# A decoder block in int8 on eight cores: contexts loaded ahead of the weights, reciprocals of tile pairs, two maxima of h, and h rounded on ScalarE

## Chip, cores and metric

One Trainium2 chip, eight cores, one program on all of them. Each core holds 128 of the 1,024 tokens and streams the same weights from HBM. No data goes between cores. The metric is the device time of the slowest core in microseconds.

In the profile PE is TensorE, PEld its weight loads, ACT ScalarE, DVE VectorE, POOL GpSimd, SP SyncE. The kernel uses SP for all loads; a DMA of SP is an instruction of that queue.

## What is computed

For a token row x (1,024 wide), a context of 1,024 x 1,024 and three weight matrices with an inner width of 2,752:

```python
q1 = fake_quant(layernorm(x), s1, z1); q2 = fake_quant(ctx, s2, z2)   # uint8, fixed scales
x  = x + q1 @ q2
y  = layernorm(x); y = y * rsqrt(mean(y*y) + 1e-6) * rmsnorm_weight
q, s     = round(y / s), max|y| / 127                    # one scale for each token
Wgq, wsg = round(Wg / wsg), max|Wg| per row / 127        # so for Wu and Wd
gate, up = q @ Wgq.T * s * wsg, q @ Wuq.T * s * wsu
h        = silu(gate) * up
q2, s2   = round(h / s2), max|h| / 127                   # one scale for each token
out      = x + q2 @ Wdq.T * s2 * wsd
```

The weights arrive in float32 and are quantized on the chip, so each weight tile needs a maximum, a reciprocal, a rounding, a transpose and an emptying of PSUM ahead of its matmuls.

## The kernel before

The program writes out the order on each engine by hand; engines meet at semaphores.

**Loads.** Gate and up weights come as 22 tiles of 128 rows x 2 x 1,024 (1 MB; the last is half), tile i into slot i modulo 6 (`w_slots` and two slots in the space of `wdT`). The context comes as four pairs of 1 MB (`w_words<-ctx`), the down weights as eight tiles of 1.4 MB (`w_words<-w_down`), the last in four parts. SP issues params, x, then a weight tile and a context pair in turn, four times, and then the other weight tiles. From tile 6 on a load waits until POOL has rounded the tile six places ahead, since it goes into the same slot (L234). The loads of down weights wait until matmuls are done with the words that they overwrite (L250).

**One weight tile** passes DVE (maximum of each row over gate and up, L489, and its reciprocal, L492), POOL (rounding to int8 in two halves, L288), PE (eight transposes of int8 pairs, L669) and ACT (emptying of PSUM into bfloat16, L335, `empty_w`).

**Attention.** ACT rounds each of eight context blocks (L349), POOL takes off the centre (L280), PE multiplies (`attend`, L717): two matmuls for the column sums, two for the product. Then DVE adds the product to x (L542), ACT makes a column term (L403), DVE adds it (L546), and a chain of small steps on DVE and ACT leads to the scale of q; ACT rounds q (L414), PE turns it, ACT empties it.

`W_BEFORE_Q` says how many tiles PE turns, and ACT empties, ahead of q: six. Ahead of the chain of x DVE takes the maxima of five tiles.

**Gate and up.** The 22 tiles make six chunks of 512 columns (the last has 192), four tiles each (`PER`). For a chunk PE multiplies eight blocks for the gate and eight for the up part, spread behind the turning of the next chunk's tiles. The weight scales, which stand in columns, are turned into rows by PE (`fill_rows`, L697) and read by ACT (L362). For chunks 0 to 2 (`POOL_GATES`) ACT copies the gate (L357) and POOL multiplies it by the scales (L295), for the others DVE does both at once (L502). ACT does the silu (L378), POOL multiplies by the up scales (L301), DVE makes h (L510) and takes the maximum of each chunk of h (L515).

POOL's gate product of chunk c stands in its queue behind the rounding of tile 4c + 8.

**Down.** For each of eight tiles DVE takes the maximum (L580), joins it with the floor (L585) and inverts it (L589), POOL rounds it in two parts of 1,536 and 1,216 columns (L308), PE turns them, ACT empties them (L335). The scale of h comes from the six maxima (L593 to L595); DVE rounds the first 1,536 columns of h (L598), ACT the other 1,216 (L439), PE turns them (`turn_q2`), ACT empties them. Then PE multiplies (L755), and DVE scales and adds x (L607, L610).

Of the kernel before, what the change touches and what calls it, by code (L numbers as in the profile page):

```python
# [33 lines left out]
def build_program(D, SK, I):  # L34
# [18 lines left out]
    W_BEFORE_Q = 6  # L53
# [25 lines left out]
    with ExitStack() as ctx:  # L79
# [39 lines left out]
        h_max = sb("h_max", [P, NCH], F32)  # L119
# [110 lines left out]
        def _(sp):  # L230
# [34 lines left out]
        def _(pool):  # L265
# [45 lines left out]
            for b in range(KS // 2):  # L311
                finish_ctx(2 * b)
                finish_ctx(2 * b + 1)
                round_w(b)
            for i in range(KS // 2, IT):
# [15 lines left out]
        def _(act):  # L331
# [47 lines left out]

            act.wait_ge(cst_made, 1)  # L380
# [5 lines left out]
            nc.scalar.activation(ln_t[:, 1:2], ln_t[:, 0:1], ACT.Sqrt).then_inc(ln1_root, 1)  # L386
            act.wait_ge(ln1_step, 8)
            nc.scalar.activation(a_int, x_t[:, :], ACT.Identity, bias=ln_b[:, 0:1], scale=ln_a[:, 0:1]).then_inc(a_rounded, 1)
            act.wait_ge(prm_step, 9)
            round_ctx(0)  # L390
            empty(("a",), aT.rearrange("p (b e) t -> p b e t", e=2), DB, dt=U8, bias=-CENTRE)
            round_ctx(1)
            act.wait_ge(row_filled, 1)
            nc.scalar.activation(row_term[:, :], row_ps[:, 0:1], ACT.Copy, scale=cst[:, 8:9]).then_inc(row_read, 1)
            act.wait_ge(row_read, 1)
            nc.scalar.activation(x_t[:, :], x_t[:, :], ACT.Identity, bias=row_term[:, 0:1]).then_inc(row_added, 1)
            for b in range(1, KS // 2):
# [6 lines left out]
            empty_w(3)  # L404
# [6 lines left out]
            for i in range(4, W_BEFORE_Q):  # L411
                empty_w(i)
# [19 lines left out]
            for j in range(Q2_AFTER + 1):  # L432
# [6 lines left out]
            nc.scalar.activation(h_int[:, part_cols(1)], h[:, part_cols(1)], ACT.Copy, scale=m2[:, 1:2])\  # L439
                .then_inc(h_rounded[1], 1)  # L440
# [18 lines left out]
        def _(dve):  # L459
# [24 lines left out]
            def weights(i):  # L484
# [6 lines left out]
                dve.wait_ge(w_maxed, i + 1)  # L491
                nc.vector.reciprocal(w_inv[0:rows(i), i, :], w_amax[0:rows(i), i, :]).then_inc(w_coef, 1)  # L492
# [44 lines left out]
            for i in range(5):  # L537
                weights(i)
# [44 lines left out]
            def d_clamp(j):  # L583
                dve.wait_ge(d_maxed, j + 1)
                nc.vector.tensor_reduce(d_amax[:, j:j + 1], d_part[:, j, 0:2], AX_X, ALU.max).then_inc(d_clamped, 1)  # L585

            def d_invert(j):
                dve.wait_ge(d_clamped, j + 1)
                nc.vector.reciprocal(d_inv[:, j:j + 1], d_amax[:, j:j + 1]).then_inc(d_coef, 1)  # L589
# [51 lines left out]
            d_invert(LAST)  # L641
# [16 lines left out]
        def _(pe):  # L658
# [111 lines left out]
            for b in range(KS // 2):  # L770
                attend(2 * b)
                attend(2 * b + 1)
                if b < KS // 2 - 1:
                    turn_w(b)
            for i in range(KS // 2 - 1, W_BEFORE_Q):
# [62 lines left out]
```

## Time and profile before

| | |
|---|---|
| runs | 149.42 us median of 3 (148.96 to 149.88) |
| the profiled execution | 148.85 us; spans of the cores 142.1 to 145.8 us |
| busy share of the page's core | DVE 73%, ACT 66%, POOL 62%, PE 55% |
| DMA | 39.2 MB, mean 269 GB/s over the span |

The page shows one core, the queries below core 2, whose span is 145.8 us. A span runs from the first to the last instruction; the execution's own time has 3.05 us more around it.

A row of the timeline tells the start and length of an instruction (or of several alike, with their count), its engine and line, what it writes and reads, and in brackets how long its engine stood idle ahead of it and what ended that. Neighbouring rows of an engine can overlap by some 0.1 us, since an instruction's end is reported after the next has begun.

### The profile page before, as it was taken

The page shows a single profiled execution, that of the slowest core. Times are in us where ns is not written, and L with a number is a line of the kernel's source. Part 1 is how long each engine was busy: PE and PEld are TensorE (multiplying, and loading weights), DVE is VectorE, ACT ScalarE, POOL GpSimd, SP SyncE. Part 2 cuts the span into 40 slices and gives each one's busy share as a digit, 9 for nine tenths or more (in the row PEclk, how much of TensorE's full clock was granted, in tenths as well). Part 3 has the DMA queues.
Part 4 walks back from the last instruction along what each step waited for, and adds up shares of the span by engine and source line. Part 5 has one row for each costly group of instructions (what it writes and reads, how often), then busy time and mean ns, then how long its engine had stood idle before and what let it go on. Part 6 is the DMA issues. An engine that isn't in the chain of part 4 may idle for free.

```text
span 145.7 us, 2250 instructions; the slowest of 8 cores (142.1 to 145.8 us)
## 1 busy us (share of the span) xinstructions
PE 80.1 (55%) x655; PEld 52.0 (36%) x655; DVE 106.5 (73%) x130; ACT 96.1 (66%) x87; POOL 90.9 (62%) x90
## 2 busy tenths in 40 slices
PE   1301496483920027994666656759924057988571
PEld 1200132122410016542333333325423047877471
DVE  1067064150888999999398699589999799999492
ACT  4203957568677057499788798788426269699850
POOL 3000479494940488329999999996495866787500
PEclk9999999959595555799999999999985555899999
DMA  5699999999999999995799999999999999700012
GB/s 20 225 288 337 319 340 349 306 340 328 369 319 319 328 313 317 290 297 223 238 301 290 301 326 355 238 390 328 311 323 317 335 332 327 258 9 4 2 72 74
DMA packets 5995, 39.20 MB, mean 269 GB/s; under 512 B 800, under 2 KB 1056, under 8 KB 1824
## 3 DMA queue, kind: packets, MB, share of 16 engines
q1 hardware_dynamic: 5984, 39.07, 83.4%
q8 instruction: 5, 0.08, 0.2%
q14 instruction: 6, 0.05, 0.1%
HBM read 38.54 MB, written 0.52 MB: 268 GB/s over the span
## 4 chain that ended last, share of the span: by engine, by line
DMA 26%; PE 16%; DVE 15%; issue 14%; POOL 13%; ACT 10%; SPq 4%; DVEq 1%; POOLq 0%; ACTq 0%
DMA w_words<-ctx 18%; POOL w_int L288 10%; DMA w_slots<-w_gate_up 7%; ACT wdT L335 6%; PE tp L669 5%; PE y_acc L755 4%; DVE w_amax L489 3%; DVE d_part L580 2%; PE gu L738 2%; SPq L235 2%; DVE h L510 1%; POOL g_buf L301 1%; DVE wdT L651 1%; DVE w_slots L598 1%; PE y_acc L717 1%
## 5 line engine op out<-in xcount | busy, mean ns | idle before, releaser
L335 ACT ACTIVATE w_words<-tp 128x2048 bf16<-128x2048 int8 (+1 forms) x22 | 40.4, 1835 | 11.1 <-PE tp L669 10.8
L489 DVE TENSOR_REDUCE w_amax<-w_slots 128x2 f32<-128x2050 f32 (+1 forms) x16 | 36.6, 2287 | 13.4 <-DMA w_slots<-w_gate_up 13.2
L288 POOL TENSOR_SCALAR w_int<-w_slots,w_inv 128x1024 int8<-128x1024 f32 (+1 forms) x32 | 35.3, 1118 | 1.8 <-DVE w_inv L492 1.0
L669 PE MATMUL tp<-ident,w_int 128*128 128x128 f16 (+1 forms) x176 | 17.2, 232 | 23.5 <-POOL w_int L288 23.5
L308 POOL TENSOR_SCALAR w_slots<-w_words,d_inv 128x1216 int8<-128x1216 f32 (+1 forms) x15 | 22.4, 1500 | 8.8 <-DVE d_inv L589 4.8
L669 PEld LDWEIGHTS tp<-ident,w_int 128*128 128x128 f16 (+1 forms) x176 | 12.1, 105 | 33.7 <-issue 33.1
L580 DVE TENSOR_REDUCE d_part<-w_words 128x1 f32<-128x2752 f32 x7 | 21.1, 3014 | 0.0
L335 ACT ACTIVATE wdT<-tp 128x1536 bf16<-128x1536 int8 (+2 forms) x15 | 18.6, 1351 | 3.4 <-PE tp L669 3.4
L280 POOL TENSOR_SCALAR wdT<-wdT 128x1024 bf16<-128x1024 uint8 x8 | 8.3, 1043 | 19.3 <-ACT wdT L349 19.0
L288 POOL TENSOR_SCALAR w_int<-wdT,w_inv 128x1024 int8<-128x1024 f32 x12 | 13.3, 1118 | 8.0 <-DVE w_inv L492 8.0
L489 DVE TENSOR_REDUCE w_amax<-wdT 128x2 f32<-128x2050 f32 x6 | 13.7, 2288 | 4.6 <-DMA wdT<-w_gate_up 4.6
L349 ACT ACTIVATE wdT<-w_words,prm,cst 128x1024 uint8<-128x1024 f32 x8 | 9.6, 1233 | 7.7 <-DMA w_words<-ctx 7.7
L669 PE MATMUL tp<-ident,w_slots 128*128 128x128 f16 (+1 forms) x99 | 9.4, 258 | 8.1 <-DVE w_slots L598 7.0
L738 PE MATMUL gu<-w_words,qT 128*128 128x512 bf16 x48 | 13.0, 411 | 0.0
L362 ACT ACTIVATE w_rows<-row_ps 128x512 f32<-128x512 f32 (+3 forms) x15 | 8.1, 542 | 6.5 <-PE row_ps L697 4.0
L738 PE MATMUL y_acc<-w_words,qT 128*128 128x512 bf16 (+1 forms) x48 | 10.5, 354 | 3.0 <-DVE h L510 3.0
L755 PE MATMUL y_acc<-wdT,q2T 128*128 128x128 bf16 (+1 forms) x154 | 10.9, 232 | 1.5 <-ACT wdT L335 1.0
L717 PE MATMUL gu<-wdT,ones 128*128 128x512 bf16 x16 | 7.9, 597 | 6.6 <-POOL wdT L280 6.5
L669 PEld LDWEIGHTS tp<-ident,w_slots 128*128 128x128 f16 (+1 forms) x99 | 8.2, 122 | 8.7 <-issue 8.7
L755 PEld LDWEIGHTS y_acc<-wdT,q2T 128*128 128x128 bf16 (+1 forms) x154 | 9.8, 105 | 2.1 <-issue 2.1
L301 POOL TENSOR_TENSOR g_buf<-g_buf,w_rows 128x512 f32<-128x512 f32 (+1 forms) x6 | 6.9, 1154 | 2.7 <-ACT g_buf L378 2.7
L717 PE MATMUL y_acc<-wdT 128*128 128x512 bf16 x16 | 8.1, 608 | 0.0
(98 smaller groups left out, 103.3 us busy)
## 6 DMA issues: line engine op xcount, KB each, us to landing
w_slots<-w_gate_up SPq DMA_DIRECT2D x15, 1024.0 KB, 11.4
w_words<-w_down SPq DMA_DIRECT2D x7, 1376.0 KB, 19.2
wdT<-w_gate_up SPq DMA_DIRECT2D x6, 1024.0 KB, 11.4
w_words<-ctx SPq DMA_DIRECT2D x4, 1024.0 KB, 19.2
w_words<-w_down SPq DMA_DIRECT2D x4, 344.0 KB, 17.3
x_t<-x SPq DMA_DIRECT2D x1, 512.0 KB, 5.8
w_slots<-w_gate_up SPq DMA_DIRECT2D x1, 512.0 KB, 10.8
out<-yw SPq DMA_DIRECT2D x1, 256.0 KB, 2.0
```

What stands on the lines that cost most here:

```text
L280: pool.tensor_scalar(ctx_q[:, k, :], ctx_int[:, k % CI, :], -CENTRE, 1.0, ALU.add, ALU.mult)\
L288: pool.tensor_scalar(w_int[0:rows(i), i % WQ, n * D:(n + 1) * D], w_floats(i)[:, n * D:(n + 1) * D], w_inv[0:rows(i), i, n:n + 1], Q_MAX7, ...
L301: pool.tensor_tensor(g_buf[:, c % 2, 0:cols], g_buf[:, c % 2, 0:cols], w_rows[:, c % 2, 1, 0:cols], ALU.mult)\
L308: pool.tensor_scalar(d_int[:, j % 2, part_cols(g)], d_stage[j][:, part_cols(g)], d_inv[:, j:j + 1], Q_MAX7, ALU.mult, ALU.mult).then_inc(d ...
L335: nc.scalar.activation(dst, turned(n, blocks, width, dt), ACT.Copy, bias=bias).then_inc(tp_emptied, 1)
L349: nc.scalar.activation(ctx_int[:, k % CI, :], ctx_pair[k // 2][:, k % 2 * D:(k % 2 + 1) * D], ACT.Identity, bias=prm[:, 3:4], scale=cst[:, ...
L489: nc.vector.tensor_reduce(w_amax[0:rows(i), i, :], with_pads, AX_X, ALU.max, apply_absolute_value=True).then_inc(w_maxed, 1)
L580: nc.vector.tensor_reduce(d_part[:, j, 0:1], d_stage[j], AX_X, ALU.max, apply_absolute_value=True).then_inc(d_maxed, 1)
L669: last = nc.tensor.transpose(tp[0:cols, n % TPS, b * P:b * P + part], words[:, at:at + cols], ident16[0:part, 0:part])
L717: last = nc.tensor.matmul(acc[:, half, :], lhs, ctx_q[:, k, half * BANK:(half + 1) * BANK], start=(k == 0), stop=(k == KS - 1))
L738: ins = nc.tensor.matmul(gate_up[c][:, n, 0:cols], qT[:, k, :], wT[c][:, n, k, :], start=(k == 0), stop=(k == KD - 1))
L755: last = nc.tensor.matmul(y, q2T[0:pair_rows(k), k, :], wdT[0:pair_rows(k), k, j * P:(j + 1) * P], start=(k == 0), stop=(k == 2 * IB - 1))
```

## The change

It has four parts.

1. SP issues x first, then context pairs 0 and 1, weight tile 0, context pairs 2 and 3, and then weight tiles 1 to 21. Params are loaded from ACT's queue, ahead of everything that ACT does. `W_BEFORE_Q` is two: the queues of ACT, PE, POOL and DVE follow. DVE takes the maxima of two tiles ahead of the chain of x; POOL rounds tile 0 between the context blocks 3 and 4; PE turns tile 0 only behind all attention matmuls; ACT rounds context block 0 ahead of x's own rounding.
2. From tile 4 to tile 19 the reciprocals of two tiles are taken at once, behind the second one's maximum.
3. The maximum of h is taken in two pieces: chunks 0 to 3 at once, behind the maximum of down tile 2, and chunks 4 and 5 at once.
4. ACT rounds both parts of h.

```diff
-    W_BEFORE_Q = 6
+    W_BEFORE_Q = 2
...
-            sp.dma_start(prm[:, :], prm_d).then_inc(prm_in, 16)
             sp.dma_start(x_t[:, :], x_in_d).then_inc(x_in, 16)
-            for b in range(KS // 2):
-                load_w(b)
-                load_ctx(b)
-            for i in range(KS // 2, IT):
+            load_ctx(0)
+            load_ctx(1)
+            load_w(0)
+            load_ctx(2)
+            load_ctx(3)
+            for i in range(1, IT):
                 load_w(i)
...
+            act.dma_start(prm[:, :], prm_d).then_inc(prm_in, 16)
             act.wait_ge(cst_made, 1)
...
-                if r == (3 if c == 0 else 1):
+                if r == 1 and c >= 0:
                     read_up_rows(c)
...
-            nc.scalar.activation(h_int[:, part_cols(1)], h[:, part_cols(1)], ACT.Copy, scale=m2[:, 1:2])\
-                .then_inc(h_rounded[1], 1)
+            for g in range(len(parts)):
+                nc.scalar.activation(h_int[:, part_cols(g)], h[:, part_cols(g)], ACT.Copy, scale=m2[:, 1:2])\
+                    .then_inc(h_rounded[g], 1)
...
+            def w_invert(i0, i1):
+
+                dve.wait_ge(w_maxed, i1)
+                part = slice(0, rows(i1 - 1))
+                nc.vector.reciprocal(w_inv[part, i0:i1, :], w_amax[part, i0:i1, :]).then_inc(w_coef, i1 - i0)
...
-            for i in range(5):
-                weights(i)
+            for i in range(2):
+                w_max(i)
+                w_invert(i, i + 1)
...
-            for i in range(5, IT):
-                weights(i)
+            for i in range(2, IT):
+                w_max(i)
+                if i < PER or i >= IT - 2:
+                    w_invert(i, i + 1)
+                elif i % 2 == 1:
+                    w_invert(i - 1, i + 1)
...
             gate(NCH - 1)
             d_max(2)
-            d_clamp(2)
+            d_clamp(2, 3)
+            hidden_max(0, 0, NCH - 2)
+            d_invert(2, 3)
             hidden(NCH - 2)
-            d_invert(2)
-            hidden_max(NCH - 2)
             hidden(NCH - 1)
-            hidden_max(NCH - 1)
+            hidden_max(1, NCH - 2, NCH)
             hidden_scale()
```

In the rows of the program's order a row is the line in that version of the file, the operation, what it writes and reads, and the size written; x2 means twice in a row. First SP's queue, its first loads, before:

```order
L242 DMA prm<-params 128x12
L243 DMA x_t<-x 128x1024
L235 DMA w_slots<-w_gate_up 128x2048
L239 DMA w_words<-ctx 128x2048
L235 DMA w_slots<-w_gate_up 128x2048
```

and the same place now:

```order
L242 DMA x_t<-x 128x1024
L239 DMA w_words<-ctx 128x2048 x2
L235 DMA w_slots<-w_gate_up 128x2048
L239 DMA w_words<-ctx 128x2048 x2
L235 DMA w_slots<-w_gate_up 128x2048 x3
L235 DMA wdT<-w_gate_up 128x2048 x2
```

The last context pair has moved from the tenth place to the sixth, and one weight tile instead of four stands ahead of the last contexts. Second ACT's queue around the end of attention, before (`wdT<-w_words` is the rounding of a context block, `w_words<-tp` the emptying of a weight tile, `h<-gu` the column term, `wdT<-yw` the rounding of q, `qT<-tp` its emptying):

```order
L349 ACTIVATE wdT<-w_words,prm,cst 128x1024 x2
L335 ACTIVATE w_words<-tp 128x16x128
L403 ACTIVATE h<-gu,cst 128x1024
L335 ACTIVATE w_words<-tp 128x16x128
L406 ACTIVATE h,norm<-x_t,less_mean 128x1024
L409 ACTIVATE norm<-norm,cst 128x1
L335 ACTIVATE w_words<-tp 128x16x128 x2
L414 ACTIVATE wdT<-yw,q_scale 128x1024
L335 ACTIVATE qT<-tp 128x1024
```

and now:

```order
L350 ACTIVATE wdT<-w_words,prm,cst 128x1024 x4
L336 ACTIVATE w_words<-tp 128x16x128
L406 ACTIVATE h<-gu,cst 128x1024
L408 ACTIVATE h,norm<-x_t,less_mean 128x1024
L411 ACTIVATE norm<-norm,cst 128x1
L336 ACTIVATE w_words<-tp 128x16x128
L416 ACTIVATE wdT<-yw,q_scale 128x1024
L336 ACTIVATE qT<-tp 128x1024
```

Before the column term stood behind the emptying of tile 2 and ahead of that of tile 3, and q was rounded behind the emptyings of tiles 4 and 5. Now the emptying of tile 0 stands ahead of the column term and that of tile 1 ahead of q. Third DVE's queue between the maxima of down tiles 2 and 3 (`d_part<-w_words`), before:

```order
L580 TENSOR_REDUCE d_part<-w_words 128x1
L585 TENSOR_REDUCE d_amax<-d_part 128x1
L510 SCALAR_TENSOR_TENSOR h<-gu,s_act,g_buf 128x512
L589 RECIPROCAL d_inv<-d_amax 128x1
L515 TENSOR_REDUCE h_max<-h 128x1
L510 SCALAR_TENSOR_TENSOR h<-y_acc,s_act,g_buf 128x192
L515 TENSOR_REDUCE h_max<-h 128x1
L593 TENSOR_REDUCE m<-h_max 128x1
L594 TENSOR_SCALAR s<-m 128x1
L595 RECIPROCAL m<-s 128x1
L598 TENSOR_SCALAR w_slots<-h,m 128x1536
L580 TENSOR_REDUCE d_part<-w_words 128x1
```

and now:

```order
L591 TENSOR_REDUCE d_part<-w_words 128x1
L596 TENSOR_REDUCE d_amax<-d_part 128x1
L522 TENSOR_REDUCE h_max<-h 128x1
L600 RECIPROCAL d_inv<-d_amax 128x1
L517 SCALAR_TENSOR_TENSOR h<-gu,s_act,g_buf 128x512
L517 SCALAR_TENSOR_TENSOR h<-y_acc,s_act,g_buf 128x192
L522 TENSOR_REDUCE h_max<-h 128x1
L604 TENSOR_REDUCE m<-h_max 128x1
L605 TENSOR_SCALAR s<-m 128x1
L606 RECIPROCAL m<-s 128x1
L591 TENSOR_REDUCE d_part<-w_words 128x1
```

The rounding of h (L598) is gone from this queue; the maxima of chunks 4 and 5 have become one behind both pieces of h, and the first four chunks have theirs here, over 2,048 columns. The maximum of chunk 3, ahead of these rows, is gone too.

## Rows read from the trace of the kernel before

**Rows 1.** Windows: from:to length, busy us of each engine (instructions), PE clock, DMA share, GB/s

```profile
7.00:67.60 60.60, 27.27 (x154) 14.05 (x156) 41.31 (x49) 37.48 (x34) 31.69 (x30) 0.80 0.99 327
67.60:70.10 2.50, 1.57 (x14) 0.96 (x16) 1.55 (x2) 2.50 (x2) 2.50 (x4) 1.00 0.17 39
70.10:124.00 53.90, 31.81 (x246) 20.53 (x248) 45.97 (x48) 38.47 (x36) 44.44 (x38) 0.85 1.00 318
23.10:25.40 2.30, 2.05 (x8) 0.64 (x8) 1.55 (x1) 1.59 (x1) 2.21 (x3) 1.00 1.00 356
36.00:39.20 3.20, 3.12 (x8) 1.19 (x9) 2.46 (x2) 1.92 (x2) 3.09 (x3) 0.51 1.01 351
```

**Rows 2.** Timeline of SP's queue: start, length, issue

```profile
1.06 0.38 SPq L242 DMA_DIRECT2D prm<-params  x1
1.50 0.42 SPq L243 DMA_DIRECT2D x_t<-x  x1
...
67.69 0.33 SPq L235 DMA_DIRECT2D w_slots<-w_gate_up  x1
```

**Rows 3.** Timeline of ACT and POOL about the first gate product

```profile
63.35 0.60 ACT L357 ACTIVATE g_buf<-gu 128x512 f32<-128x512 f32 x1
...
64.16 1.27 POOL L295 TENSOR_TENSOR g_buf<-g_buf,w_rows 128x512 f32<-128x512 f32 x1 [4.69 <-ACT g_buf L357]
65.40 2.22 POOL L288 TENSOR_SCALAR w_int<-w_slots,w_inv 128x1024 int8<-128x1024 f32 x2
```

**Rows 4.** Timeline of DVE and ACT from x's arrival to q's scale

```profile
7.53 1.28 DVE L521 BATCH_NORM_STATS2 ln_stat<-x_t 128x6 f32<-128x512 f32 x2 [3.69 <-DMA x_t<-x]
...
23.85 2.29 DVE L489 TENSOR_REDUCE w_amax<-w_slots 128x2 f32<-128x2050 f32 x1 [3.52 <-DMA w_slots<-w_gate_up]
...
33.49 2.37 ACT L349 ACTIVATE wdT<-w_words,prm,cst 128x1024 uint8<-128x1024 f32 x2 [2.28 <-DMA w_words<-ctx]
...
38.90 1.21 ACT L403 ACTIVATE h<-gu,cst 128x1024 f32<-128x1024 f32 x1 [1.28 <-PE gu L717]
...
39.64 1.28 DVE L542 SCALAR_TENSOR_TENSOR x_t<-y_acc,cst,x_t 128x1024 f32<-128x1024 f32 x1 [0.72 <-PE y_acc L717]
...
40.00 1.88 ACT L335 ACTIVATE w_words<-tp 128x2048 bf16<-128x2048 int8 x1
...
41.10 1.54 DVE L546 SCALAR_TENSOR_TENSOR x_t<-x_t,h 128x1024 f32<-128x1024 f32 x1 [0.17 <-DVE x_t L542]
...
46.76 2.29 DVE L489 TENSOR_REDUCE w_amax<-wdT 128x2 f32<-128x2050 f32 x1
49.16 0.17 DVE L492 RECIPROCAL w_inv<-w_amax 128x2 f32<-128x2 f32 x1
49.26 2.29 DVE L489 TENSOR_REDUCE w_amax<-w_slots 128x2 f32<-128x2050 f32 x1
```

**Rows 5.** Timeline of DVE from the last weight tiles to the rounding of h

```profile
99.45 0.69 DVE L515 TENSOR_REDUCE h_max<-h 128x1 f32<-128x512 f32 x1
...
104.12 3.02 DVE L580 TENSOR_REDUCE d_part<-w_words 128x1 f32<-128x2752 f32 x1
...
114.54 0.42 DVE L510 SCALAR_TENSOR_TENSOR h<-y_acc,s_act,g_buf 128x192 f32<-128x192 f32 x1 [0.28 <-POOL g_buf L301]
115.06 0.35 DVE L515 TENSOR_REDUCE h_max<-h 128x1 f32<-128x192 f32 x1
...
116.32 1.71 DVE L598 TENSOR_SCALAR w_slots<-h,m 128x1536 int8<-128x1536 f32 x1
```

**Rows 6.** Timeline of ACT and PE in the tail

```profile
116.30 1.31 ACT L439 ACTIVATE w_slots<-h,m 128x1216 int8<-128x1216 f32 x1 [2.60 <-DVE m L595]
119.07 2.58 ACT L335 ACTIVATE q2T<-tp 128x1536 bf16<-128x1536 int8 x2 [1.45 <-PE tp L669]
...
124.98 12.47 ACT L335 ACTIVATE wdT<-tp 128x1536 bf16<-128x1536 int8 x10 [0.86 <-PE tp L669]
...
138.19 0.51 PE L697 MATMUL row_ps<-ident,d_amax 128*128 128x128 f32 x3 [1.42 <-ACT w_rows L362]
```

More of the change, by code:

```diff
@@ L309, in round_d @@
                                    ALU.mult, ALU.mult).then_inc(d_rounded if j < LAST else d_last_rounded[g], 1)
[L311 to L315, printed above, removed]
+            for k in range(KS):
+                if k == KS // 2:
+                    round_w(0)
+                finish_ctx(k)
+            for i in range(1, IT):
                 round_w(i)
@@ L410, in _ @@
                                  scale=(1.0 + RMS_EPS) / D).then_inc(ln2_root, 1)
-            for i in range(4, W_BEFORE_Q):
+            for i in range(1, W_BEFORE_Q):
                 empty_w(i)
@@ L420, in _ @@
                     silu(NCH - 3)
-                if i in (W_BEFORE_Q, (c + 1) * PER) and i != W_BEFORE_Q or i == W_BEFORE_Q:
+                if r == 0:
                     read_gate_rows(c)
-                if r == (3 if c == 0 else 1):
+                if r == 1 and c >= 0:
                     read_up_rows(c)
-                if r == 0 and c < NCH - 2 and c > 0:
+                if r == 0 and 0 < c < NCH - 2:
                     silu(c - 1)
-                if r == (3 if c == 0 else 2) and c < POOL_GATES:
+                if r == 2 and 0 <= c < POOL_GATES:
                     copy_gate(c)
@@ L482, in _, with w_max @@
             nc.vector.tensor_tensor(cst[:, 7:8], cst[:, 5:6], cst[:, 6:7], ALU.mult).then_inc(prm_step, 1)
-            def weights(i):
+            def w_max(i):
                 if i == 0:
@@ L571, in _ @@
                     hidden(c)
-                    hidden_max(c)
                 if c + 1 >= POOL_GATES and i % PER == 1:
@@ L581, in d_max, with d_clamp, d_invert @@
                                         apply_absolute_value=True).then_inc(d_maxed, 1)
[L583 to L589, printed above, removed]
+            def d_clamp(j0, j1):
+                dve.wait_ge(d_maxed, j1)
+                nc.vector.tensor_reduce(d_amax[:, j0:j1], d_part[:, j0:j1, 0:2], AX_X, ALU.max).then_inc(d_clamped, j1 - j0)
+            def d_invert(j0, j1):
+                dve.wait_ge(d_clamped, j1)
+                nc.vector.reciprocal(d_inv[:, j0:j1], d_amax[:, j0:j1]).then_inc(d_coef, j1 - j0)
             def hidden_scale():
-                dve.wait_ge(h_maxed, NCH)
+                dve.wait_ge(h_maxed, 2)
                 link(m2_step, nc.vector.tensor_reduce(m2[:, 0:1], h_max[:, :], AX_X, ALU.max))
@@ L769, in _ @@
             last.then_inc(row_filled, 1)
[L770 to L775, printed above, removed]
+            for k in range(KS):
+                attend(k)
+            for i in range(W_BEFORE_Q):
                 turn_w(i)
             turn(("q",), P, (q_rounded, 1, q_int.bitcast(F16), D // 2))
+            for i in range(W_BEFORE_Q, PER):
+                turn_w(i)
             for c in range(NCH - 1):
-                among = [i for i in chunk_tiles(c + 1) if i >= W_BEFORE_Q]
+                among = chunk_tiles(c + 1)
                 steps = [(n, k) for n in range(2) for k in range(KD)]
```

44 lines of the change are left out of this document (19 added, 25 removed).

## Prediction

> **What bounds the kernel now.** I read the busy time by stages first. From 7 to 67.6 us the 16 DMA engines are busy 0.99 of the time at 327 GB/s, from 70.1 to 124 us 1.00 at 318 GB/s, and between these two stretches lie 2.50 us with a share of 0.17 [rows 1]. So the loads are the bound until 124 us and a little beyond, with one hole in them, worth 2.50 x 0.83 = 2.1 us. What follows is a tail of dependent work.
>
> Second, who made the hole: the timeline of SP's queue has one weight load alone at 67.69, and the full rate is back at 70.1, so an issue into an empty queue takes up to 2.4 us to become data [rows 2]. This is tile 15; its slot is that of tile 9 (six slots), and SP waits for tile 9's rounding on POOL. POOL's timeline shows the cause: it stood 4.69 us idle before its gate product of chunk 0, waiting for ScalarE's copy of the gate, and rounded tile 9 only behind it, from 65.40 to 67.62 [rows 3]. Chunk 0 was late because q was late.
>
> Third, the tail, by the timelines of DVE and ACT. DVE's row for the maximum of tile 1 of the down weights, at 104.12 (T0 from here on), names no wait, and none of its rows from there to 116.32 waits for a load [rows 5]. ACT empties ten half tiles without a gap from 124.98 to 137.45, and PE's fill of the output scales at 138.19 waits for the ACT copy behind them [rows 6]. So the end hangs on ACT's queue, and that queue hangs on the moment when the scale of h is known (ACT's rounding of h, 116.30).
>
> **The start.** prm leaves SP's queue, so x is issued at 1.06 instead of 1.50 [rows 2]: all loads come 0.44 us earlier. Taken: -0.4 (between -0.44 and 0). prm now leaves from ACT's queue beside x; were it as late as x, the nine small constants would stand ahead of x's statistics on DVE. That lies beside the wait for the context and is bounded by 0 to +0.3.
>
> **Contexts first.** The tiles come every (23.85 - 7.53)/5 = 3.26 us behind x [rows 4]. Context pair 3 was the eighth megabyte after x (ACT starts on it at 33.49) and is now the fifth, which was in use at 23.85: 23.4 after the shift. From ACT's start on that pair to the first step of x1 on DVE it took 39.64 - 33.49 = 6.15 us, so this step comes at 29.5. Here the new order on ACT costs: tile 0 is emptied ahead of the column term, while before the column term came first (38.90) and the emptying (1.88 us, 40.00) after it. PE turns tile 0 only behind the last attention matmul, so ACT empties from 30.3 to 32.1 and makes the column term (1.21 us) until 33.3, and the second step of x1, 41.10 before, starts at 33.35 where it could have started at 31. From that step to the next weight maximum DVE takes 46.76 - 41.10 = 5.66 us [rows 4]: q is known at 39.0, 7.7 us earlier.
>
> DVE then has tiles 2, 3 and 4 still to do that it had done before: 2.49 us each (46.76 to 49.26), so it reaches tile 5 at about 46.3 against 46.76. Most of the 7.7 us is eaten by DVE's own backlog; what stays is that q itself, its turning and ACT's emptying are out of the way early.
>
> Is there a new hole? Tile 10 needs tile 4's slot. Tile 4's reciprocal now waits for tile 5's maximum (one for the pair): about 48.7, and POOL's two halves take 2.22 us from there [rows 3], so 51.0, and 53.4 with the 2.4 us of [rows 2]. The 14 loads up to tile 9 last until 7.1 + 14 x 3.26 = 52.7. That is a hole of 0.7 if PE does the last eight attention matmuls as before, in 3.12 us at a granted clock of 0.51 (the low level, 1.2 GHz), and none if it does them as the eight from 23.1 us, in 2.05 us at 1.00 (2.4 GHz) [rows 1], which brings q 1.1 us forward. Taken: +0.3, between 0 and +0.7.
>
> The old hole: a pair of maxima with its reciprocal takes DVE 4.7 us, so the pairs behind come at 53.4 and 58.0 and POOL ends tile 6 at 55.6 and tile 8 at 60.3. Chunk 0's matmuls can follow tiles 4 and 5 on PE. Its up scales follow tile 6; for them ACT now waits (tile 7's place before, tile 5's now), and behind them stand one emptying (1.88) and the copy of the gate (0.60 [rows 3]): with the fill on PE and its reading on ACT some 5 us behind POOL, so 60.6. POOL's gate product then waits 0 to 1 us instead of 4.69, tile 9 is rounded by 64.3 and tile 15 issued 3.4 us earlier than 67.69, while the loads would run dry at 67.6 - 0.4 = 67.2. With 2.4 us for the start of a load, the hole closes with 0.5 us to spare. Taken: -2.1 (between -2.1 and -1.0 if PE stays at the low level there).
>
> **Reciprocals of pairs.** Eight of 0.17 us (about 2.49 - 2.29 = 0.2 with what shows of their gaps) are spared; before the tail DVE waits for loads in any case, so this is 0 on the path. The price, a later release of the even tile's slot, is the hole of tile 10 counted above; the later slots have more than one load queued behind them.
>
> **Two maxima of h.** Ahead of T0 DVE loses the 0.69 us of chunk 2's maximum (99.45 [rows 5]), of which about 0.6 shows. Since T0 has no wait for a load but loads follow closely, I take -0.2 (0 to -0.6). Behind T0 three maxima go (0.69, 0.69 and 0.35, with gaps about 0.7 + 0.75 + 0.45 = 1.9) and two come: one over 2048 columns and one over 704. From 512 columns in 0.69 us and 2752 in 3.02 [rows 5] a column costs 1.04 ns, so they take 2.28 and 0.89, with gaps 3.3. But 0.28 us of the old time (114.54) was a wait for POOL that is now covered. So the scale of h comes 3.3 - 1.9 - 0.3 = 1.1 us later against T0: three maxima that lay in or ahead of DVE's waits for loads now stand in the tail.
>
> **h rounded on ScalarE.** DVE loses 1.71 us (116.32), so its later maxima come 1.71 - 1.1 = 0.6 us earlier. ACT rounds both parts: 1536 columns by 1.31 x 1536/1216 = 1.65 us, then 1216 in 1.31. Before it rounded one part, waited 1.45 us for PE and emptied q2 from 119.07, 2.77 us after its start [rows 6]. Now its own two roundings end 2.9 us after the start, and PE has turned the first part by then: +0.1. Together with the +1.1, less 0.2 because ACT's first part is a little quicker than DVE's was, ACT's queue stands +1.0 later against T0, and since its ten half tiles have no gap, the end stands +1.0 later too (between -0.6, if DVE sets it, and +1.4).
>
> **The sum.** -0.4 + 0.3 - 2.1 - 0.2 + 1.0 = -1.4 us. The profiled execution took 148.85 us, 3.05 more than its span of 145.8; that gives 147.45. The median of the runs, 149.42, is 0.57 above it: 148.0 on that scale.
>
> **Rivals.** *A: the hole stays.* If the gate copy of chunk 0 is late for another reason (PE at the low level, ACT held by the up scales that it now waits for at tile 5), the 2.1 us are not won: -0.4 - 0.2 + 1.0 = +0.4, so 149.8. For it: the closing has 0.5 us of room. Against it: POOL alone was ready 4.69 us before the gate was.
>
> *B: DVE sets the tail.* Then taking the rounding from it counts: -0.4 + 0.3 - 2.1 - 0.2 - 0.6 = -3.0, so 146.4. For it: no row of DVE behind T0 waits for a load [rows 5]. Against it: ACT has no gap from 124.98 to 137.45 [rows 6]. The Trainium skill (Perfetto Trace Analysis, Optimizing Scalar/DVE Operations) advises to move work from a saturated DVE to ScalarE; by that rule this rival is the outcome. The trace of before disagrees, because ScalarE's queue is full in the same stretch.
>
> *C: slower.* The slots of tiles 2 to 5 now hang on q's chain on DVE, since only two tiles are measured ahead of it. Each us by which that chain starts later than 33.35 is a us of hole ahead of tile 8 or 10, where before five tiles were measured early. The kernel gets slower by 1% from 2.9 us of such a delay on (-1.4 + 2.9 = +1.5); a context pair that lands one place later (3.26 us) would do it. With 4 us: 149.42 - 1.4 + 4 = 152.0. Against it: five megabytes have landed by 23.85 in the trace.
>
> **Chances.** Forecast (-0.6 to -2.2 us) 0.50, A 0.22, B 0.17, C 0.11. About 1% is what a measurement of this kernel can tell from no change; it lies at 147.93, inside the forecast. Faster: B and somewhat under 2/3 of the forecast, 0.17 + 0.30 = 0.47. The same: the rest of the forecast and A, 0.20 + 0.22 = 0.42. Slower: C, 0.11. The range reaches from most of B to A with its bounds, 146.2 to 150.0; the forecast's own is 147.2 to 148.8.
>
> **What would show it.** The hole: DMA share 0.95 or more from 60 to 75 us, and the slot load of tile 15 issued by 65. The start: x issued at about 1.1. q: the second step of x1 near 33.4, behind ACT's emptying and column term. The tail: ACT's first rounding of h starts 13.2 us after T0 instead of 12.2, its emptying of ten half tiles still without a gap, the end about 1 us farther from T0. Wrong it would be if a stretch with a low DMA share stands ahead of 60 us, or if ACT shows gaps among its last half tiles.

## The result, and the profile after

Both kernels ran 20 times in turn on one chip. The changed kernel took 147.95 us in the median (147.26 to 150.53), the kernel before 148.99 us (148.26 to 150.25): a ratio of 0.9929, 95% interval 0.9904 to 0.9954. That is a gain of 0.7%, inside 1%, so by the bound of the prediction it belongs to "the same", on its faster side. Ratios here and below go by executions in the faster of two states that the program shows, and of the profiles below only those of e8 and e9 fell in the slower one. The profiled execution took 147.34 us, its spans 141.7 to 145.2 us; the page and the rows below show core 7, whose span is 145.2.

The windows after, with the columns of [rows 1], show that the hole is gone:

```profile
7.00:60.00 53.00, 26.82 (x155) 14.37 (x156) 35.31 (x49) 34.26 (x31) 28.88 (x27) 0.81 0.99 315
60.00:75.00 15.00, 9.92 (x63) 5.33 (x61) 10.84 (x8) 12.41 (x11) 12.30 (x12) 0.89 1.01 332
75.00:124.00 49.00, 28.65 (x221) 18.40 (x221) 42.29 (x41) 34.05 (x32) 37.17 (x32) 0.80 1.00 324
...
44.00:49.00 5.00, 1.23 (x9) 0.78 (x10) 4.90 (x4) 3.28 (x2) 2.51 (x4) 0.50 0.92 275
```

From 60 to 75 us the DMA share is 1.01, where 2.50 us at 0.17 lay before [rows 1]. Ahead of that the rate is lower, 315 against 327 GB/s, and a shallow dip (0.92, so 0.4 us of 5) lies at 44 to 49 us on this core.

Why the hole closed, by the timelines of SP, POOL and DVE (start, length):

```profile
62.78 0.33 SPq L235 DMA_DIRECT2D w_slots<-w_gate_up  x1
...
59.25 1.27 POOL L296 TENSOR_TENSOR g_buf<-g_buf,w_rows 128x512 f32<-128x512 f32 x1
60.50 2.21 POOL L289 TENSOR_SCALAR w_int<-w_slots,w_inv 128x1024 int8<-128x1024 f32 x2
...
32.35 1.23 DVE L554 SCALAR_TENSOR_TENSOR x_t<-x_t,h 128x1024 f32<-128x1024 f32 x1 [1.80 <-ACT h L406]
```

The gate product has no wait in brackets, where POOL stood 4.69 us [rows 3]; tile 9 is rounded by 62.71 and tile 15 issued at 62.78 instead of 67.69 [rows 2]. The second step of x1 stands at 32.35 instead of 41.10 [rows 4].

The start, by the timelines of SP, ACT and DVE:

```profile
1.05 0.38 SPq L242 DMA_DIRECT2D x_t<-x  x1
...
1.06 0.40 ACTq L381 DMA_DIRECT2D prm<-params  x1
...
7.50 0.16 DVE L473 RECIPROCAL cst<-prm 128x1 f32<-128x1 f32 x1 [6.30 <-DMA prm<-params]
...
8.45 1.29 DVE L528 BATCH_NORM_STATS2 ln_stat<-x_t 128x6 f32<-128x512 f32 x2
```

x is issued 0.45 us earlier, but params, 6 KB from ACT's queue, come as late as x itself, and on this core x's statistics begin at 8.45 (7.53 on core 2 before [rows 4]).

The tail, by the timelines of DVE and ACT:

```profile
102.09 3.02 DVE L591 TENSOR_REDUCE d_part<-w_words 128x1 f32<-128x2752 f32 x1
...
110.03 2.29 DVE L522 TENSOR_REDUCE h_max<-h 128x1 f32<-128x2048 f32 x1
...
113.46 0.89 DVE L522 TENSOR_REDUCE h_max<-h 128x1 f32<-128x704 f32 x1
...
137.13 0.75 DVE L614 SCALAR_TENSOR_TENSOR yw<-y_acc,s,w_rows 128x512 f32<-128x512 f32 x1 [3.16 <-ACT w_rows L363]
...
142.51 0.29 DVE L617 TENSOR_TENSOR yw<-yw,x_t 128x128 f32<-128x128 f32 x1
...
115.23 2.77 ACT L442 ACTIVATE w_slots<-h,m 128x1536 int8<-128x1536 f32 x2 [4.49 <-DVE m L606]
117.91 2.56 ACT L336 ACTIVATE q2T<-tp 128x1536 bf16<-128x1536 int8 x2
120.36 2.58 ACT L336 ACTIVATE wdT<-tp 128x1536 bf16<-128x1536 int8 x2
124.06 12.47 ACT L336 ACTIVATE wdT<-tp 128x1536 bf16<-128x1536 int8 x10 [1.13 <-PE tp L675]
```

T0 is 102.09 (104.12 before). The first rounding of h starts 115.23 - 102.09 = 13.14 us behind it, 12.18 before. ACT's ten half tiles again have no gap, and DVE waits 3.16 us for ACT.

### The profile page after: what moved, and what is told of

It is laid out like the page before. It is cut to its first block, busy times and chain, and to the rows that moved or that the text cites. A ratio compares the mean times of both kernels' runs of the same rounds, so it can differ in the third digit from the quotient of the medians.

```text
span 145.1 us, 2219 instructions; the slowest of 8 cores (141.7 to 145.2 us)
## 1 busy us (share of the span) xinstructions
PE 78.7 (54%) x649; PEld 52.5 (36%) x655; DVE 102.6 (71%) x117; ACT 97.1 (67%) x88; POOL 90.4 (62%) x90
## 4 chain that ended last, share of the span: by engine, by line
DMA 31%; DVE 19%; issue 17%; PE 11%; POOL 8%; ACT 8%; SPq 2%; DVEq 1%; POOLq 0%; ACTq 0%
DMA w_words<-ctx 14%; DMA w_words<-w_down 9%; DVE w_amax L492 8%; DMA w_slots<-w_gate_up 8%; POOL w_int L289 7%; PE y_acc L761 6%; DVE d_part L591 4%; PE tp L675 3%; ACT wdT L336 3%; ACT w_slots L442 2%; ACT q2T L336 2%; SPq L235 1%; SPq L239 1%; PE row_ps L703 1%; DVE yw L560 1%
## 5 line engine op out<-in xcount | busy, mean ns | idle before, releaser
L675 PE MATMUL tp<-ident,w_int 128*128 128x128 f16 (+1 forms) x176 | 17.9, 234 | 24.4 <-POOL w_int L289 24.2
L309 POOL TENSOR_SCALAR w_slots<-w_words,d_inv 128x1216 int8<-128x1216 f32 (+1 forms) x15 | 21.7, 1458 | 7.8 <-PE tp L675 4.7
L761 PE MATMUL y_acc<-wdT,q2T 128*128 128x128 bf16 (+1 forms) x154 | 11.6, 240 | 2.1 <-ACT wdT L336 1.5
L761 PEld LDWEIGHTS y_acc<-wdT,q2T 128*128 128x128 bf16 (+1 forms) x154 | 10.6, 110 | 2.8 <-issue 2.8
L744 PE MATMUL y_acc<-w_words,qT 128*128 128x512 bf16 (+1 forms) x46 | 10.0, 352 | 2.7 <-DVE h L517 1.6
L703 PE MATMUL row_ps<-ident,w_amax 128*128 128x128 f32 (+1 forms) x44 | 8.1, 303 | 0.2 <-issue 0.2
L675 PE MATMUL tp<-ident,wdT 128*128 128x128 f16 x8 | 1.2, 301 | 11.4 <-ACT wdT L416 6.7
```

Source lines behind the costliest of these rows:

```text
L309: pool.tensor_scalar(d_int[:, j % 2, part_cols(g)], d_stage[j][:, part_cols(g)], d_inv[:, j:j + 1], Q_MAX7, ALU.mult, ALU.mult).then_inc(d ...
L675: last = nc.tensor.transpose(tp[0:cols, n % TPS, b * P:b * P + part], words[:, at:at + cols], ident16[0:part, 0:part])
L703: last = nc.tensor.transpose(row_ps[:, b * P:b * P + part], column.to_broadcast([part, P]), ident32[0:part, 0:part])
L744: ins = nc.tensor.matmul(gate_up[c][:, n, 0:cols], qT[:, k, :], wT[c][:, n, k, :], start=(k == 0), stop=(k == KD - 1))
L761: last = nc.tensor.matmul(y, q2T[0:pair_rows(k), k, :], wdT[0:pair_rows(k), k, j * P:(j + 1) * P], start=(k == 0), stop=(k == 2 * IB - 1))
```

## The experiments

Each ratio below is to the kernel before on the same chip. The table has means over the eight cores of one profiled execution, read on each core from rows like those just shown: the start of the second maximum of down weights over 2,752 columns (T0), the first start of a rounding of h, the end of DVE's last row, and the span.

| run | T0 | h rounded, behind T0 | DVE's end, behind T0 | span's end, behind DVE's | ratio |
|---|---|---|---|---|---|
| before, first chip | 103.01 | 12.03 | 39.52 | 2.03 | 1 |
| changed, first chip | 100.47 | 13.15 | 40.89 | 2.47 | 0.9929 |
| e1 tail alone | 101.62 | 13.23 | 41.02 | 2.00 | 1.0031 |
| e2 tail undone | 100.12 | 11.96 | 39.27 | 2.47 | 0.9892 |
| e3 six maxima | 99.99 | 11.94 | 39.62 | 2.47 | 0.9922 |
| e4 params first | 99.24 | 13.14 | 40.72 | 2.03 | 0.9897 |
| before | 101.64 | 11.90 | 39.42 | 2.04 | 0.9997 |
| changed | 98.99 | 13.15 | 40.84 | 2.46 | 0.9939 |
| e5 single reciprocals | 98.49 | 13.24 | 40.92 | 2.59 | 0.9897 |
| e6 column term first | 98.97 | 13.14 | 40.80 | 2.51 | 0.9880 |
| e7 start kept, tail of before | 99.90 | 11.89 | 39.18 | 2.07 | 0.9788 |
| e8 half tile behind the rounding | 99.72 | 11.93 | 41.19 | 2.02 | 0.9930 |
| e9 as e8, first part on DVE | 100.16 | 11.96 | 39.83 | 1.99 | 0.9826 |
| e10 half tile ahead of it, PE reordered | 99.97 | 11.96 | 38.40 | 1.99 | 0.9746 |

e1 to e4 ran on one chip, the next four on a second, e7 to e9 on a third, e10 on a fourth. The kernel before has T0 at 103.01 and at 101.64 on two chips, so T0 is compared on one chip only.

**The tail alone and the tail undone.** e1 is the kernel before with parts 3 and 4 of the change:

```diff
-                    hidden_max(c)
...
+            hidden_max(0, 0, NCH - 2)
...
+            hidden_max(1, NCH - 2, NCH)
...
-                nc.vector.tensor_scalar(h_int[:, part_cols(0)], h[:, part_cols(0)], m2[:, 1:2], None, ALU.mult)\
```

> The kernel before with two of the four parts alone: two maxima of h, and h rounded on ScalarE. Loads, order and reciprocals are those of before. My theory (ScalarE's queue sets the end of the tail, and it starts when the scale of h is known): T0, DVE's maximum of the second down tile, about 0.2 us earlier, the first rounding of h 13.2 us after T0 instead of 12.0 to 12.2, the end 40.6 to 41 us after T0 instead of 39.5; time +0.9 to +1.2 us, ratio 1.006 to 1.008. Rival (DVE sets the tail, so a freed DVE counts): time -0.6 us, ratio 0.996.

Measured: 1.0031, interval 0.9988 to 1.0074, 41.02 us from T0 to DVE's end: no gain, as the theory had it, but a smaller loss, which this interval does not tell from none. e2 is the changed kernel with this taken back; e3 takes back only the two maxima and leaves both roundings on ACT:

> The changed kernel with the tail of before: six maxima of h, one for each chunk, and DVE rounding the first part of h. Loads first and pairs of reciprocals stay. My theory: T0 as in the changed kernel or up to 0.6 us later, h rounded 12.1 us after T0, the end 39.5 us after T0 instead of 40.9; time about 1.1 us under the changed kernel, so near 146.9, ratio to before 0.985. Rival (DVE sets the tail): 0.6 us over the changed kernel, ratio 0.997.

> The changed kernel with six maxima of h, but with ScalarE rounding both parts of h. It takes the two parts of the tail from each other. My theory: the maxima are the whole cost, and the rounding on ScalarE costs its queue 0 to 0.2 us, so within 0.3 us of the kernel with the whole tail undone: ratio to before 0.985 to 0.987, h rounded 12.1 us after T0, the end 39.5 to 39.7 after T0. Rival (DVE sets the tail): 1.7 us under the kernel with the whole tail undone, ratio 0.974.

e2: 0.9892 (0.9832 to 0.9952); e3: 0.9922 (0.9887 to 0.9957). Neither came as low as expected, and both intervals overlap that of the changed kernel: in time the price of the new tail is not shown, though DVE's end comes 1.3 to 1.6 us nearer to T0 without it. Part of the reason lies ahead of T0. DVE's rows for the maximum of the last weight tile, core 2 before and core 7 after:

```profile
96.04 2.28 DVE L489 TENSOR_REDUCE w_amax<-w_slots 64x2 f32<-64x2050 f32 x1
...
94.80 2.28 DVE L492 TENSOR_REDUCE w_amax<-w_slots 64x2 f32<-64x2050 f32 x1
```

From there to T0 (104.12 and 102.09) it takes DVE 8.08 us with six maxima and 7.29 with two, and neither core waits for a load in between. On the chip of e1 to e4 it takes 8.08 in e3 and 7.33 in e4 in the mean. So up to 0.79 us of the new tail's price is won back ahead of T0. The two parts of the price come apart too: the two maxima make DVE's end 1.1 to 1.3 us later (e4 and the changed kernel against e3), the rounding on ACT 0.35 (e3 against e2), since from the first rounding of h to ACT's emptying of q2 it takes 2.34 us in e2 and 2.68 in e3, in the mean.

Of who sets the tail, the timelines of DVE's last rounding in e2 and in e3 (core 7) tell more than the times. First e2, whose T0 is 101.05:

```profile
131.78 1.04 DVE L656 TENSOR_SCALAR w_slots<-w_words,d_inv 128x1536 int8<-128x1536 f32 x1 [0.17 <-DVE d_inv L600]
134.26 0.75 DVE L618 SCALAR_TENSOR_TENSOR yw<-y_acc,s,w_rows 128x512 f32<-128x512 f32 x1 [1.44 <-ACT w_rows L363]
```

and e3, whose T0 is 98.99:

```profile
128.57 1.04 DVE L653 TENSOR_SCALAR w_slots<-w_words,d_inv 128x1536 int8<-128x1536 f32 x1 [0.17 <-DVE d_inv L601]
132.78 0.75 DVE L615 SCALAR_TENSOR_TENSOR yw<-y_acc,s,w_rows 128x512 f32<-128x512 f32 x1 [3.17 <-ACT w_rows L363]
```

Without the rounding DVE stands at its last tile 29.58 us behind T0 instead of 30.73, and then waits 3.17 us for ACT instead of 1.44. Taking work from DVE buys a longer wait, and DVE's end comes no nearer to T0 (39.62 against 39.27): rival B falls.

**Params.** e4 loads params ahead of x on SP again, in the changed kernel:

```diff
+            sp.dma_start(prm[:, :], prm_d).then_inc(prm_in, 16)
             sp.dma_start(x_t[:, :], x_in_d).then_inc(x_in, 16)
...
-            act.dma_start(prm[:, :], prm_d).then_inc(prm_in, 16)
```

> The changed kernel with the load of params again from SP, as the first one, so x is issued 0.44 us later and ScalarE issues no load. My theory: params land at 2.8 us instead of with x; x's landing moves by 0 to 0.4 us; and the last drain on SP, which took 0.4 us more in the changed kernel, is short again. So the time stays within 0.3 us of the changed kernel, ratio to before 0.991 to 0.995. Rival (the earlier x is worth its whole 0.44 us): ratio 0.996.

Measured: 0.9897 (0.9859 to 0.9935), from 0.9929 or 0.9939 with params on ACT's queue. It is lower than expected, but the intervals overlap. What the trace shows is clearer. DVE's timeline of e4 has, on core 7,

```profile
2.87 0.16 DVE L473 RECIPROCAL cst<-prm 128x1 f32<-128x1 f32 x1 [1.67 <-DMA prm<-params]
```

so DVE waits 1.67 us for params when they go first and 6.30 us when they go beside x. And the end of the span comes 2.03 us behind DVE's instead of 2.47. Over all profiles this column splits cleanly: 2.46 to 2.59 in the six rows whose kernel loads params from ACT's queue, 1.99 to 2.07 in the others. So the move costs 0.4 us at the end. The earlier issue of x is not seen to pay it back: DVE starts on the last weight tile at 91.91 us in e4 and in e3 alike (means over cores), which differ ahead of that in the place of params and in the maxima of the first chunks of h.

**Pairs.** e5 takes every reciprocal alone:

```diff
-                if i < PER or i >= IT - 2:
+                if True:
```

> The changed kernel with every reciprocal of an x tile taken alone again, none in pairs. Theory (the loads are held by the slots that ScalarE's queue frees, not by the pairs): time within 0.3 us of the changed kernel, T0 within 0.3 us of its T0, the partial dips of the DMA share at 44 to 49 us still there. Rival (a pair makes the even tile wait, and this is what the dips at 44 to 49 us come from): dips gone, T0 and the time 0.3 to 0.7 us earlier.

Measured: 0.9897 (0.9837 to 0.9957) beside 0.9939 (0.9901 to 0.9976) of the changed kernel, so the intervals overlap; T0 is 0.5 us earlier. The dip at 44 to 49 us did not move:

```profile
44.00:49.00 5.00, 3.17 (x21) 2.14 (x19) 4.79 (x5) 3.77 (x3) 4.44 (x5) 0.50 0.90 300
```

0.90, as in the changed kernel on that chip (core 7). But there is a second dip behind it, and that one is made by the pairs. POOL's timeline and the window from 49 to 52 us on core 7, first in the changed kernel on that chip, then in e5:

```profile
47.02 4.40 POOL L289 TENSOR_SCALAR w_int<-wdT,w_inv 128x1024 int8<-128x1024 f32 x4 [2.49 <-DVE w_inv L499]
49.00:52.00 3.00, 2.63 (x12) 1.75 (x13) 2.90 (x3) 1.95 (x2) 2.41 (x3) 0.50 0.82 216
...
45.00 2.21 POOL L289 TENSOR_SCALAR w_int<-wdT,w_inv 128x1024 int8<-128x1024 f32 x2 [0.28 <-DVE w_inv L499]
49.00:52.00 3.00, 3.00 (x15) 1.71 (x14) 2.88 (x3) 1.95 (x3) 2.37 (x3) 0.56 0.96 303
```

With pairs POOL waits 2.49 us for the reciprocal of tiles 4 and 5, and tile 10, which goes into tile 4's slot, is issued at 49.30; with single reciprocals it waits 0.28, and tile 10 is issued at 47.28. In the mean over the eight cores the share from 49 to 52 us is 0.83 with pairs and 0.98 without, so 0.4 us of 3. That is about what T0 gained. The size varies: over the other kernels with pairs this share lies between 0.81 and 0.97.

**The column term.** e6 puts it ahead of the emptying of tile 0 on ACT, which the prediction held to cost 2.4 us of q's chain (33.35 where it could have been 31):

```diff
-            empty_w(0)
-
             act.wait_ge(attn_mm, 1)
             nc.scalar.activation(col_term, gu_flat, ACT.Identity, bias=cst[:, 7:8], scale=cst[:, 5:6]).then_inc(col_made, 1)
+            empty_w(0)
```

> The changed kernel with the column term of q's first tile ahead of the first slot release on ScalarE, so that the second x step needn't wait for it (1.80 us before the step in the changed kernel). Theory: the second x step starts 1.0 to 1.8 us earlier (near 30.6 us); the dips at 44 to 49 us (about 0.4 us of transfer) close, so T0 and the time are 0 to 0.4 us earlier; the tail after T0 is unchanged (40.9 us). Rival (the release now comes later by the column term's 1.2 us, and the load that waits for it with it): a new dip at the first release, time 0.3 to 1.0 us later.

Measured: 0.9880 (0.9822 to 0.9937). DVE's timeline of core 7:

```profile
30.33 1.98 DVE L553 SCALAR_TENSOR_TENSOR x_t<-x_t,h 128x1024 f32<-128x1024 f32 x1 [0.17 <-DVE x_t L549]
```

The step starts at 30.33 instead of 31.69 and its wait of 1.39 us is gone, but it takes 1.98 us instead of 1.23, so it ends 0.6 us earlier. The share from 44 to 49 us is 0.96 instead of 0.90, but from 49 to 52 us it is 0.71 instead of 0.82: the dip has moved and not closed. T0 is the same (98.97 and 98.99). The time is lower by 0.6%, which T0 and the tail do not explain; the intervals overlap.

**Together.** e7 has the new order of loads and the pairs, params first, the column term first, six maxima, and the first part of h on DVE.

> The changed kernel's start and middle with the tail of before: params first on SP, column term ahead of the first slot release, six maxima of h, first part of h rounded on DVE. Theory (the costs and gains found so far add up): T0 as in the changed kernel or 0.5 us earlier, first rounding of h 12.0 us after T0, last vector instruction 39.3 us after T0 (changed kernel 40.9), end of the span 2.0 us behind that (changed kernel 2.45); ratio 0.980 to 0.986. Rival (they don't add up, since the same wait hides several): 0.988 to 0.992, as with one of them undone alone.

Measured: 145.27 us beside 147.64, 0.9788 (0.9733 to 0.9844): faster than the kernel before, and below both intervals of the changed kernel (0.9904 to 0.9954 and 0.9901 to 0.9976), which did not run on this chip. It lies a little under the range expected if the gains add up, and clear of the rival's. None of the gains is clear of noise by itself.

**ACT's queue as the bound.** Its queue in the tail has two holes: the wait for the scale of h, and 1.13 us behind the emptying of down tile 1. e8 turns and empties the first half of down tile 1 ahead of the turned h, but behind the roundings of h.

```diff
+            empty_d(1, 0)
             for g, (b0, b1) in enumerate(parts):
                 empty(("q2", g), q2T[:, 2 * b0:2 * b1, :].rearrange("p (b e) t -> p b e t", e=2), b1 - b0)
...
+            turn_d(1, (0,))
             turn_q2()
+            turn_d(1, (1,))
```

> As the kernel with both parts of h on ScalarE and six maxima, params first and column term first, and the first half of down tile 1 turned on PE and emptied on ScalarE ahead of the turned h, so that POOL's slot for tile 2 comes free earlier. Theory (ScalarE's queue sets the tail, and its one gap of 1.13 us there comes from that slot): the gap closes to under 0.3 us, the last vector instruction ends 38.6 to 38.9 us after T0 against 39.62 with six maxima and both roundings on ScalarE in the old turning order; ratio 0.976 to 0.984. Rival (PE's matmuls, which now get the turned h 1.2 to 1.6 us later, or DVE's maxima set the tail): 39.5 or more.

Measured: 0.9930 (0.9897 to 0.9963), 41.19 us: worse by 1.6 than e3 (40.80 to 41.66 over the cores, e3 39.46 to 40.14), on the rival's side. The timelines of ACT and PE, core 7:

```profile
117.17 1.25 ACT L336 ACTIVATE wdT<-tp 128x1280 bf16<-128x1280 int8 x1
120.88 12.47 ACT L336 ACTIVATE wdT<-tp 128x1536 bf16<-128x1536 int8 x10 [2.47 <-PE tp L677]
...
117.64 2.50 PE L763 MATMUL y_acc<-wdT,q2T 128*128 128x128 bf16 x22 [1.88 <-ACT q2T L336]
119.94 1.38 PE L677 MATMUL tp<-ident,w_slots 128*128 128x128 f16 x11
```

ACT's gap grew from 1.13 to 2.47 us. PE holds the matmuls of down tile 0 ahead of the turning of tile 2; they wait for the turned h, which now comes later, and ACT waits for PE.

A run of the same with the first part of h on DVE was meant to tell whether DVE binds then:

> As the run with the first half of down tile 1 ahead of the turned h, but with the first part of h rounded on DVE as before the change. Theory: ScalarE is freed of 1.57 us, but DVE's maxima come 1.1 to 1.7 us later and reach POOL's roundings one tile each 3.5 us (ScalarE 2.7 us a tile): DVE becomes the bound, the last vector instruction ends 38.9 to 39.3 us after T0, no better than with both roundings on ScalarE; ratio 0.978 to 0.986. Rival (ScalarE alone sets the tail): 38.0 or less, ratio 0.970 to 0.976.

Measured: 0.9826 (0.9764 to 0.9889). Its interval does not meet that of e8, so in this order ACT is better off without the first part of h. It is no better than e7. ACT waits 2.47 us for PE as in e8, so whether DVE would bind without that wait stays open.

e10 mends both: the half tile goes into ACT's wait for the scale of h, and PE turns tile 2 ahead of the matmuls of tile 0. Both roundings of h are on ACT, the maxima are six.

```diff
+            empty_d(1, 0)

             act.wait_ge(h_coef, 1)
...
+            turn_d(1, (0,))
             turn_q2()
+            turn_d(1, (1,))
+            turn_d(2)
+            for j in range(3, LAST):
+                down(j - 3)
+                if j == LAST - 1:
+                    down(j - 2)
```

> Both roundings of h on ScalarE, six maxima, params first, column term first; the first half of down tile 1 is turned and emptied ahead of the scale of h, in ScalarE's wait of 3.24 us for it, and PE turns down tile 2 ahead of the matmuls of down tile 0 (which wait for the turned h), the later tiles' matmuls likewise one tile behind until tile 6. Theory (ScalarE's queue sets the tail, and its gaps there come from PE's queue standing at the matmuls of tile 0): no gap over 0.5 us behind the emptying of q2; ScalarE's emptying of tile 6 then ends at the pace of DVE's maxima, and the last vector instruction ends 37.2 to 38.3 us after T0 (39.6 with six maxima alone, 41.2 with tile 1's half behind the rounding of h); ratio 0.966 to 0.976. Rival (PE's matmuls at the end, or POOL's roundings, set it): 39.0 to 39.6, ratio 0.978 to 0.985.

Measured: 143.74 us beside 147.51, 0.9746 (0.9692 to 0.9800), the lowest ratio of all, though its interval overlaps that of e7, with a tail of 38.40 us, 1.2 shorter than e3's and 0.1 longer than forecast. ACT and POOL on core 5:

```profile
109.66 1.45 ACT L336 ACTIVATE wdT<-tp 128x1536 bf16<-128x1536 int8 x1
112.83 2.77 ACT L441 ACTIVATE w_slots<-h,m 128x1536 int8<-128x1536 f32 x2 [1.72 <-DVE m L607]
115.52 2.56 ACT L336 ACTIVATE q2T<-tp 128x1536 bf16<-128x1536 int8 x2
117.96 3.70 ACT L336 ACTIVATE wdT<-tp 128x1280 bf16<-128x1280 int8 x3
122.09 7.59 ACT L336 ACTIVATE wdT<-tp 128x1536 bf16<-128x1536 int8 x6 [0.43 <-PE tp L677]
130.14 2.58 ACT L336 ACTIVATE wdT<-tp 128x1536 bf16<-128x1536 int8 x2 [0.46 <-PE tp L677]
...
119.94 2.80 POOL L309 TENSOR_SCALAR w_slots<-w_words,d_inv 128x1536 int8<-128x1536 f32 x2 [0.69 <-DVE d_inv L601]
123.43 2.80 POOL L309 TENSOR_SCALAR w_slots<-w_words,d_inv 128x1536 int8<-128x1536 f32 x2 [0.69 <-DVE d_inv L601]
```

No gap on ACT behind the emptying of q2 is over 0.46 us, and POOL goes at DVE's pace: a tile each 123.43 - 119.94 = 3.49 us, waiting for d_inv. It did so in the kernel before as well, on core 2:

```profile
128.68 2.80 POOL L308 TENSOR_SCALAR w_slots<-w_words,d_inv 128x1536 int8<-128x1536 f32 x2 [0.68 <-DVE d_inv L589]
132.16 2.80 POOL L308 TENSOR_SCALAR w_slots<-w_words,d_inv 128x1536 int8<-128x1536 f32 x2 [0.68 <-DVE d_inv L589]
```

But there ACT emptied its last ten half tiles without a gap [rows 6], and here it waits 0.43 and 0.46 us among them. So in e10 DVE's pace reaches the queue on which the end hangs. Whether it pays there that ACT rounds h is not shown, since no run has this order with the first part on DVE; nor were the two changes of e10, the half tile in ACT's wait and the order on PE, run apart.

## Why the prediction came out as it did

The time, 147.95, stands beside 148.0 on paper, but that nearness is luck: two errors cancel in it. The kernel before ran at 148.99 where the three runs shown had 149.42, and the gain was 1.04 us in the medians where the sum had 1.4. Within the sum more errors cancel. What the loads of a core read in each stretch, as the mean over the eight cores (rate of the window times its length), shows it; the third column is worked out at 325 GB/s, about the rate of these stretches, and minus is earlier:

| stretch | MB before, after | worth, us | term of the sum |
|---|---|---|---|
| 0 to 36 us | 10.38, 10.51 | -0.4 | the start, -0.4 |
| 36 to 58 us | 7.30, 6.72 | +1.8 | tile 10, +0.3 |
| 58 to 75 us | 4.66, 5.57 | -2.8 | the hole, -2.1 |
| 75 to 100 us | 7.91, 8.08 | -0.5 | none |

Together that is -1.9 us, and DVE's start on the last weight tile moved from 94.90 to 92.98. Point by point, against means over cores:

**The hole.** Taken -2.1; it closed as described, POOL's 4.69 us went, tile 15 was issued 1.5 us earlier than the 64.3 written down, and rival A falls. The share from 58 to 75 us rose from 0.85 to 1.00, 2.4 us of 17.

**The start.** Taken -0.4, and as a gain of the whole it failed. x landed at 6.0 us instead of 6.9, and up to 36 us the loads were 0.4 us ahead. But "all loads come 0.44 us earlier" did not hold beyond that: tile 9 landed at 52.5 us after and at 52.6 before, and e3 and e4 reach the last weight tile at the same time. The step also left out what a second queue costs at the end: 0.44 us from DVE's last row to the end of the span.

**Tile 10.** Taken +0.3, and this term was too small: from 36 to 58 us the loads lost 1.8 us. Only 0.7 of it is idle time (share 0.97 instead of 1.00); in the rest the engines were busy at a lower rate, and why stays open. The hole of tile 10 itself was there, a little earlier than forecast: e5 shows that the pair delays tile 10 by 2 us and that this is worth about 0.4 us. What the step left out is that tiles 8 and 9 also wait, for the maxima that DVE takes only behind q's chain. On core 7 POOL has

```profile
40.49 2.21 POOL L289 TENSOR_SCALAR w_int<-w_slots,w_inv 128x1024 int8<-128x1024 f32 x2 [8.86 <-DVE w_inv L499]
```

so it waits 8.86 us for the reciprocal of tile 2; tile 8, which goes into that tile's slot, is issued at 42.77 us, where it was issued at 32.63 before (core 7 as well). That this makes the dips ahead of 49 us is argued, not tested.

**Maxima ahead of T0.** Taken -0.2, at most -0.6. It is -0.79 on cores that wait for no load behind the last weight tile, and -0.62 in the mean (8.11 to 7.49). So 2.54 - 0.62 = 1.92 us of T0's gain come from the loads, where -0.4 + 0.3 - 2.1 = -2.2 was written. The sum to T0, -2.4, was met by -2.54, again by errors that cancel.

**The tail.** Taken +1.0; the first rounding of h came 1.12 us later behind T0 (forecast 1.1, the maxima took 2.29 and 0.89 where 2.28 and 0.89 were worked out), DVE's end 1.37 later. The mechanism held, the size was 0.4 short: from the first rounding to the emptying of q2 it takes as long as before (2.67 and 2.68, where -0.1 was written), and 0.24 us lie behind that, of which no run shows the cause. The prediction weighed the Trainium skill (Perfetto Trace Analysis, Optimizing Scalar/DVE Operations), by which it may make sense to offload work from a saturated DVE to ScalarE. e3 disagrees here: against e2 DVE is 1.15 us earlier at its last tile and then waits 1.73 us longer for ACT. e10 has the offload and the lowest ratio, but does not take its part apart.

**The sum.** -2.54 + 1.37 + 0.44 = -0.73, which is what the spans show in the mean (144.56 to 143.83). The medians show 1.04; the other 0.3 is not in the spans of these two profiles. The profiled execution before had 3.05 us around its span, the later ones of the table mostly 1.9 to 2.1, so its 148.85 was a poor base for a sum.

Rival C did not happen as written: the second step of x1 stood at 32.35, 1.0 us ahead of the 33.35 from which it counted. But its mechanism, slots that hang on q's chain, can have a part in what the loads lost between 36 and 58 us.

## What to carry to other kernels

A gain in a stage that the loads bound is kept only if what is put off to the tail is priced there: here 2.5 us were won ahead of T0 and 1.8 given back behind it. An earlier first load is kept only if the later loads do not wait for buffers: here 0.4 us were ahead at 36 us and gone at 58. Before work is moved to another engine, read which engine the last one waits for in that stage, and look in the other engines' in-order queues for what stands ahead of the work that it waits for; a few turns, matmuls and one emptying in another order moved the tail by 1.2 us here, about what the whole change brought. A share of a window should be read on all cores and on both sides of its bounds: the dip that the pairs make here lies behind 49 us, and a window from 44 to 49 us shows nothing of it. A small load beside the first large one was best issued first on the same queue here: that cost nothing at the last weight tile and saved 0.4 us at the end.

## Not expected

A load of 6 KB is waited for 1.67 us when it goes first and 6.30 us when another queue issues it beside x and the context (core 7). A single load from ACT's queue at the start of the program makes the end of the span 0.4 us later, in all six profiles that have one.

In each pair of cores (0 and 1, 2 and 3, and so on) one got x first in both profiles, and not in every pair the same one. Before the change x landed at 6.1 to 6.6 us on cores 1, 3, 4 and 7 and at 7.3 to 7.6 on the others; after it at 4.6 to 4.9 us on cores 0, 3, 5 and 6 and at 7.1 to 7.6 on cores 1, 2, 4 and 7. So x landed 1.9 to 3.0 us earlier on four cores and 0.5 to 1.5 us later on cores 1, 4 and 7. Core 7 has the longest span.

The order in which ACT and PE hold the turning of the down tiles moved the end by 2.8 us (41.19 to 38.40) with the same instructions.
